# Token lists of a routed attention kernel: 32-row position codes, and three of eight head pairs listed inside the loop

**Trace summary.** The page is one execution under the profiler, slowest core; times in us unless marked ns, Lnnn a source line. Parts: engine busy times, 40 slices in busy tenths (PEclk is TensorE's granted clock), DMA queues, the critical chain, the costliest instruction groups (busy, mean ns, idle before and its releaser), DMA issues.

```text
span 582.8 us, 9547 instructions
## 1 busy us (share of the span) xinstructions
PE 454.2 (78%) x3285; PEld 224.6 (39%) x3286; DVE 390.3 (67%) x1042; ACT 310.8 (53%) x447; POOL 207.0 (36%) x282
## 2 busy tenths in 40 slices
PE   4765622868899999999999999999999972019993
PEld 4323522622233434324333333334333351018993
DVE  8789500278478879878878888788789745013661
ACT  3334000103468767767867868678787941006662
POOL 3100677111224143443534435434001101712886
PEclk9797555555689989989988999899899975559998
DMA  7544200004401001001001001000000020140331
GB/s 224 99 145 108 57 7 6 2 0 147 147 4 31 2 6 31 3 5 33 4 5 31 3 6 31 4 17 18 3 0 2 2 74 5 54 122 7 27 29 11
DMA packets 26347, 22.05 MB, mean 38 GB/s; under 512 B 6272, under 2 KB 22464, under 8 KB 26304
## 3 DMA queue, kind: packets, MB, share of 16 engines
q1 hardware_dynamic: 15632, 16.56, 9.4%
q0 software_dynamic: 7296, 2.96, 4.4%
q10 hardware_dynamic: 3376, 1.98, 1.8%
HBM read 12.89 MB, written 8.93 MB: 37 GB/s over the span
## 4 chain that ended last, share of the span: by engine, by line
PE 60%; DVE 15%; issue 9%; POOL 6%; DMA 3%; another core or an unknown queue 2%; ACT 2%; POOLq 0%; SPq 0%; DVEq 0%; ACTq 0%
PE OP L1402 17%; PE ST L1386 12%; PE SC L1344 6%; PE ST L1366 6%; DVE tile_max L1001 5%; POOL out L633 4%; PE SC L1342 4%; PE SC L1297 3%; DVE PR L867 2%; PE OP L1410 2%; POOL slots_dram L625 2%; DMA QS<-MT 2%; DMA KV<-slots_dram 1%; PE OP L1483 1%
## 5 line engine op out<-in xcount | busy, mean ns | idle before, releaser
L1001 DVE TENSOR_REDUCE tile_max<-SC 128x1 f32<-128x410 f32 (+1 forms) x512 | 271.3, 576 | 59.4 <-PE SC L1342 51.3
L726 ACT ACTIVATE PR<-ST 128x1024 f32<-128x1024 f32 (+1 forms) x224 | 208.7, 961 | 62.5 <-PE ST L1386 56.6
L539 POOL DMA_INDIRECT G<-kv_dram,idx x104 | 107.7, 1036 | 175.2 <-ACT PR L726 108.9
L1386 PE MATMUL ST<-QS,KT 51*128 51x512 bf16 (+1 forms) x416 | 109.5, 402 | 3.9 <-DMA QS<-MT 3.6
L1402 PE MATMUL OP<-PR,VS 128*32 128x512 f32 x768 | 109.7, 645 | 0.4 <-ACT PR L726 0.4
L1342 PE MATMUL SC<-KT,QS 48*128 48x410 bf16 x256 | 80.8, 371 | 1.8 <-ACT KT L692 1.0
L1344 PE MATMUL SC<-KT,QS 48*128 48x409 bf16 x128 | 47.3, 370 | 4.3 <-issue 0.8
L1386 PEld LDWEIGHTS ST<-QS,KT 51*128 51x128 bf16 (+1 forms) x416 | 29.2, 96 | 51.8 <-issue 37.1
L633 POOL DMA_INDIRECT out<-PR,owner x24 | 37.6, 1568 | 28.6 <-issue 27.7
L1346 PE MATMUL SC<-KT,QS 48*128 48x358 bf16 x128 | 43.3, 338 | 3.1 <-DVE tile_max L1001 2.2
L1366 PE MATMUL ST<-C,OS 128*128 128x32 f32 x248 | 39.7, 285 | 0.2
(11 more groups left out here) (240 smaller groups left out, 536.2 us busy)
## 6 DMA issues: line engine op xcount, KB each, us to landing
kv_dram<-KV SPq DMA_DIRECT2D x4, 512.0 KB, 2.9
WE<-in_w_fc SPq DMA_DIRECT2D x1, 2048.0 KB
WE<-in_w_proj SPq DMA_DIRECT2D x1, 2048.0 KB
G<-kv_dram,idx POOLq DMA_INDIRECT x104
slots_dram<-zeros ACTq DMA_DIRECT2D x1, 1548.0 KB, 10.6
KV<-slots_dram SPq DMA_DIRECT2D x1, 1548.0 KB, 7.6
q_parts_dram<-QP SPq DMA_DIRECT2D x3, 512.0 KB, 3.7
QS<-q_parts_dram SPq DMA_DIRECT2D x16, 96.0 KB
```

What stands on the lines that cost most here:

```text
L539: pool.indirect_dma_start(G[:, i % 2, slot_of(s), :], None, kv_dram, bass.IndirectOffsetOnAxis(ap=idx[:, i, s:s + 1].bitcast(U32), axis=0) ...
L726: nc.scalar.activation(PR[:, k, 0:cols], ST[:, (KSTEPS * n + k) % 2, 0:cols], ACT.Exp, scale=float(D) ** -0.5).then_inc(exp_done, 1)
L1001: v.tensor_reduce(tile_max[:, n % 2, at_col:at_col + 1], bank(RING_AT["unit", u])[:, 0:410 - f], AX.X, ALU.max).then_inc(s_reduced, 1)
L1386: last = mm(ST[:, at_step % 2, 512 * e:512 * e + 512], KT[rows, i % 2, P * tile:P * tile + P], QS[rows, i % 2, CHUNK * c:CHUNK * (c + 1)], ...
```

**Timings so far.**

| what | value |
|---|---|
| median of 3 runs | 581.48 us (580.05 to 585.22) |
| profiled execution, its own time | 584.61 us |
| its span | 582.8 us |
| TensorE matmul busy | 454.2 us, 78% |
| VectorE busy | 390.3 us, 67% |
| ScalarE busy | 310.8 us, 53% |
| GpSimd busy | 207.0 us, 36% |

**Task.**

```python
h1 = relu(h @ r_w1.T + r_b1)
routing_scores = sigmoid(sigmoid(h1 @ r_w2.T + r_b2))
k_keep = int(2048 * 0.4)                      # 819
_, top_idx = top_k(routing_scores.T, k_keep)  # per head
keep[head, top_idx] = True
w = softmax(where(keep, q @ k.T / sqrt(8), -1e30))
out = w @ v
x = x + ga * out
...
```

**Change tried.** A position is coded as 32 rows by 28 codes rather than 64 by 14, so the two heads of a pair share one matmul per token tile (56 columns of weights, 64 moving), and 16 matmuls make a pair's product instead of 32. The product is copied once instead of twice; it is turned by eight small matmuls instead of two. The lists of pairs 0 to 4 are made ahead of the loop, with columns made pair by pair on VectorE. Those of pairs 5, 6 and 7 are made in the loop: GpSimd makes the columns, VectorE the one-hots in steps 11, 15 and 19, TensorE the product in the same step between the scores of k = 3 and `turn_m`, and the turn to partitions one step later; ScalarE copies both, and GpSimd adds the row numbers.

```diff
-HALF = P // 2
-CODES = 2 * BLOCKS
+ROWS = 32
+GROUPS = P // ROWS
+CODES = GROUPS * BLOCKS
+AHEAD = 5
+LIST_BESIDE = {NQ * (i - 3) + 3: i for i in range(AHEAD, NP)}
...
         def tokens_of(i):
-            return SC[:, [0, 2][i % 2], 0:HALF], [OP[:, 0:STEPS], ST[:, 0, 0:STEPS]][i % 2]
+            if i >= AHEAD:
+                n = NQ * (i - 3) + 3
+                return (ST[0:2 * CODES, (KSTEPS * n + 3) % 2, 768:768 + 2 * ROWS],
+                        ST[:, (KSTEPS * (n + 1) + 3) % 2, 896:896 + STEPS])
+            return SC[0:2 * CODES, [0, 2][i % 2], 0:2 * ROWS], [OP[:, 0:STEPS], ST[:, 0, 0:STEPS]][i % 2]
...
-            sp.wait_ge(idx_ready, NP)
+            sp.wait_ge(columns_ready, AHEAD)
             for n, w_part in enumerate((w_fc, w_proj)):
...
+            def columns(i):
+                done = 3 * (i - AHEAD)
+                pool.wait_ge(idx_mm, i - AHEAD + 1)
+                pool.wait_ge(v_ready, i - 1)
...
+                nc.gpsimd.tensor_tensor(by_code_of, key_of[:, i, :, :].rearrange("p t (e a) -> p (t e) a", a=1)
...
+                nc.gpsimd.tensor_scalar(by_code_of, by_code_of, 0.0, None, ALU.is_equal).then_inc(columns_late, 1)
+                pool.wait_ge(columns_late, done + 2)
+                nc.gpsimd.tensor_tensor(by_tile, by_tile, token.rearrange("p (t c) -> p t c", c=1)
+                                        .to_broadcast([P, NT, 2 * CODES]), ALU.mult).then_inc(columns_late, 1)
+            def index(i):
+                pool.wait_ge(rows_copied, i - AHEAD + 1)
...
             for i in range(2, NP):
+                if AHEAD <= i + 1 < NP:
+                    columns(i + 1)
+                if i >= AHEAD:
+                    index(i)
+                    pool.wait_ge(idx_ready, i + 1)
+                elif i + 1 >= AHEAD:
+                    pool.wait_ge(columns_late, 3)
                 if i >= 3:
                     weighted(i - 3)
                 gathers(i)
...
+            def copy_codes(i):
                 act.wait_ge(idx_mm, i + 1)
                 if i >= 2:
                     act.wait_ge(row_mm, i - 1)
-                for e in range(2):
-                    rows = slice(32 * e, 32 * e + CODES)
-                    nc.scalar.activation(by_code[rows, i % 2, :], tokens_of(i)[0][rows, :], ACT.Copy)\
-                        .then_inc(code_copied, 1)
+                nc.scalar.activation(by_code[:, i % 2, :], tokens_of(i)[0], ACT.Copy).then_inc(code_copied, 1)
+            def copy_rows(i):
+                act.wait_ge(row_mm, i + 1)
...
+            for i in range(AHEAD):
+                copy_codes(i)
...
                     copy_ot(n - 1)
+                if n in LIST_BESIDE:
+                    copy_codes(LIST_BESIDE[n])
+                if n - 1 in LIST_BESIDE:
+                    copy_rows(LIST_BESIDE[n - 1])
                 weights(n, 4, 3)
...
-            columns(0, 2, 1)
-            onehot(0)
-            columns(2, 4, 2)
-            onehot(1)
-            index(0)
-            columns(4, H, 3)
-            for i in range(2, NP):
+            for i in range(AHEAD):
+                columns(i)
                 onehot(i)
-                index(i - 1)
-            index(NP - 1)
+                if i >= 1:
+                    index(i - 1)
+            index(AHEAD - 1)
...
-                units(min(first, NU), min(first + 10, NU))
+                units(min(first, NU), min(first + 3, NU))
+                if n in LIST_BESIDE:
+                    onehot(LIST_BESIDE[n])
+                units(min(first + 3, NU), min(first + 10, NU))
...
-                for e in range(2):
-                    for t in range(NT):
-                        last = mm(tokens_of(i)[0][32 * e:32 * e + CODES, :], B1[:, 2 * i + e, t, :], A1[:, i % 2, e, :, t],
-                                  start=(t == 0), stop=(t == NT - 1), skip_group_check=True)
+                for t in range(NT):
+                    last = mm(tokens_of(i)[0], B1[:, i % AHEAD, t, :, :].rearrange("p e c -> p (e c)"), A1[:, i % 2, :, :, t],
+                              start=(t == 0), stop=(t == NT - 1), skip_group_check=True)
...
-                for hi in range(2):
-                    last = mm(tokens_of(i)[1][HALF * hi:HALF * (hi + 1), :], by_code[:, i % 2, :], to_row[0:64, hi, :],
-                              start=True, stop=True)
+                for w in range(GROUPS):
+                    for e in range(2):
+                        last = mm(tokens_of(i)[1][ROWS * w:ROWS * (w + 1), :], by_code[:, i % 2, ROWS * e:ROWS * (e + 1)],
+                                  to_row[0:2 * CODES, e, w, :], start=(e == 0), stop=(e == 1))
...
-            for i in range(NP):
+            for i in range(AHEAD):
                 index_mm(i)
                 row_to_partition(i)
...
-                    pe.wait_ge(idx_ready, NP)
+                    pe.wait_ge(idx_ready, AHEAD)
...
+                    if k == 5 and n in LIST_BESIDE:
+                        pe.wait_ge(code_copied, LIST_BESIDE[n] + 1)
+                    if k == 5 and n - 1 in LIST_BESIDE:
+                        pe.wait_ge(rows_copied, LIST_BESIDE[n - 1] - AHEAD + 1)
...
                             turn_o(n - 1, (2, 3))
+                        if n in LIST_BESIDE:
+                            index_mm(LIST_BESIDE[n])
+                        if n - 1 in LIST_BESIDE:
+                            row_to_partition(LIST_BESIDE[n - 1])
                         if n + 1 < NCH:
                             turn_m(n + 1)
```

More of the change, by code:

```diff
@@ L108, in constants @@
     cols["before"] = (p[:, None] % H == p[None, :] % H) & (p[:, None] // H < p[None, :] // H)
-    cols["place"] = np.broadcast_to(np.arange(HALF), (P, HALF))
+    cols["place"] = np.broadcast_to(np.arange(ROWS), (P, ROWS))
     u, js = np.arange(NT) // CHUNKS, np.arange(NT) % CHUNKS
@@ L112, in constants @@
     cols["code"] = np.broadcast_to(np.arange(CODES), (P, CODES))
-    to_row = np.zeros((P, 2, STEPS))
+    to_row = np.zeros((P, 2, GROUPS, STEPS))
     for e in range(2):
         for c in range(CODES):
-            to_row[32 * e + c, c % 2, 6 * e + c // 2] = 1
+            to_row[CODES * e + c, e, c % GROUPS, 6 * e + c // GROUPS] = 1
     cols["to_row"] = to_row.reshape(P, -1)
@@ L211, in build @@
         lo_of = sb("lo_of", [P, H, NT], FP16)
-        key_of = sb("key_of", [P, H, NT], FP16)
-        place16 = sb("place16", [P, HALF, NT], FP16)
+        key_of = sb("key_of", [P, NP, NT, 2], FP16)
+        place16 = sb("place16", [P, ROWS, NT], FP16)
         ABUF = sb("ABUF", [P, 2112])
[L215 to L219, removed]
+        A1 = ABUF[:, 0:1024].bitcast(FP16).rearrange("p (b e q t) -> p b e q t", b=2, e=2, q=ROWS)
+        B0 = WE.rearrange("p n c -> p (n c)")[:, 0:AHEAD * NT * CODES].bitcast(FP16)\
+            .rearrange("p (i t e c) -> p i t e c", i=AHEAD, t=NT, e=2)
+        by_code = sb("by_code", [2 * CODES, 2, 2 * ROWS])
+        rows16 = sb("rows16", [P, STEPS])
+        B1 = sb("B1", [P, AHEAD, NT, 2, CODES], FP16)
         idx = sb("idx", [P, NP, STEPS], I32)
@@ L369, in build @@
         idx_mm = sem("idx_mm")
+        columns_late = sem("columns_late")
+        rows_copied = sem("rows_copied")
+        row_sum = sem("row_sum")
         row_mm = sem("row_mm")
@@ L446, in _ @@
             sp.wait_ge(qparts_out, 16 * PARTS)
-            sp.wait_ge(qs_zero, 3)
+            sp.wait_ge(qs_zero, 2)
             def load_q(i):
@@ L523, in _ @@
             nc.gpsimd.tensor_copy(place16[:, :, :], cc("place").rearrange("p (q a) -> p q a", a=1)
-                                  .to_broadcast([P, HALF, NT])).then_inc(place_ready, 1)
+                                  .to_broadcast([P, ROWS, NT])).then_inc(place_ready, 1)
             pool.wait_ge(place_ready, 1)
@@ L606, in _ @@
             prep_v(1)
-            for i in range(2, NP):
+            def columns(i):
+                done = 3 * (i - AHEAD)
+                pool.wait_ge(idx_mm, i - AHEAD + 1)
+                pool.wait_ge(v_ready, i - 1)
+                by_code_of = B1[:, i % AHEAD].rearrange("p t e c -> p (t e) c")
+                by_tile = B1[:, i % AHEAD].rearrange("p t e c -> p t (e c)")
+                shape = [P, NT * 2, CODES]
+                nc.gpsimd.tensor_tensor(by_code_of, key_of[:, i, :, :].rearrange("p t (e a) -> p (t e) a", a=1)
+                                        .to_broadcast(shape),
+                                        cc("code").rearrange("p (h c) -> p h c", h=1).to_broadcast(shape),
+                                        ALU.subtract).then_inc(columns_late, 1)
+                pool.wait_ge(columns_late, done + 1)
+                nc.gpsimd.tensor_scalar(by_code_of, by_code_of, 0.0, None, ALU.is_equal).then_inc(columns_late, 1)
[4 more added lines that the diff above has]
+                pool.wait_ge(rows_copied, i - AHEAD + 1)
+                pool.wait_ge(v_ready, i)
+                if i + 1 < NP:
+                    pool.wait_ge(columns_late, 3 * (i + 1 - AHEAD + 1))
```

(77 more changed lines are left out.)

**Estimate beforehand.** It took a TensorE, ScalarE and VectorE chain to bound the front and a nearly full TensorE the loop. Saving 32 us ahead and losing 7 inside gave net 25 us, hence 557 us, range 545 to 570.

**Outcome.** Change in run time: -3.7%.

The changed kernel takes 561.99 us (median of 10 runs, 556.58 to 567.72) against 581.35 us before (578.77 to 585.22). The ratio is 0.9633, 95% interval 0.9595 to 0.9672: faster by 3.7%. The ratio leaves out executions that lay over 1.5% above the fastest of the same kernel, so it is a little lower than the quotient of the two medians. The profiled execution of the kernel after took 559.42 us (span 557.6), that of the kernel before 584.61 us (span 582.8).

The account below looks back on a forecast made before the run.

Parts of the forecast that it names:

- 32 us gained ahead of the loop: Lists ahead of the loop: fewer pairs, cheaper pairs, columns cut by pair and fewer stalls together save 32 us.
- Three pairs off the chain, 12.9 us: Chain ahead of the loop: three pairs fewer at 4.3 us each save 12.9 us.
- Five pairs cheaper by 0.75 us each, because the row turn grows by 1.2 us: Lists ahead: fewer index matmuls save 1.7 us, one copy 0.22, sixteen row passes cost about 1.2; 3.8 us together.
- Columns in one piece, some 4 us: VectorE ahead of the loop: twelve heads' columns, 2 x 2.9 us, cut by pair, hide behind TensorE, saving some 4 us.
- Half of 21 us of gaps saved: ScalarE's copies during the gathers: with five copies instead of sixteen, stalls come later in its work; 11 us saved, an estimate.
- 7 us lost in the loop, 2.3 us a pair on a full TensorE: Loop: each late pair adds 32 TensorE passes at 0.05 to 0.1 us, nearly all exposed; about 2.3 us each, 7 together.
- GpSimd's columns and VectorE's one-hots fit into idle time: Loop: the late pairs' columns on GpSimd and one-hots on VectorE (0.69 us) fit into those engines' idle time.
- The way to slower, each step waiting out a further step for its maximum rows: Loop: index matmuls ahead of the maxima's turn delay six steps by some 9 us each; about 610 us, slower chance 0.03.

**Why the prediction was right, and where its terms were off.**

The forecast was 557 us, range 545 to 570, from 32 us gained ahead of the loop and 7 lost in it. The measured 561.99 us lies in the range. The direction and the two parts, a gain ahead of the loop and a smaller loss in it, were right. Both terms were too small, and their errors mostly cancelled; that the sum came so close is in part luck, for the reason given for one of the largest terms, the gaps, is refuted below.

The main cause of the measured outcome: the lists ahead of the loop end at 72.30 us instead of 116.02, which brings the first exponential 35.7 us earlier, and the three lists inside the loop give some 15.7 us back. (In the two profiled executions some 5 us more come from a higher granted clock in the loop's first steps, which no run ties to the change.) With the late lists left out (earlier lists copied in their place) the kernel took 543.28 us, and the loop, measured from the first to the last copy of the maxima, 314.56 us instead of 330.29. With all eight lists ahead in the new form it took 550.13 us: the front was 5.3 us later, the loop 15.4 us shorter. So the form with 32 rows by 28 codes, together with columns made pair by pair, is what made the kernel faster, and the move of three pairs into the loop made it slower by 9 to 12 us (by ratios to the kernel before and by medians).

Point by point:

- *Three pairs off the chain, 12.9 us.* Right at the old price of a pair, 4.30 us. In the new form a pair takes only 2.73 us, and the move itself saved 5.3 us at the front.
- *Five pairs cheaper by 0.75 us each, because the row turn grows by 1.2 us.* Mis-sized. The sixteen small passes took 0.43 us against 0.39 for four before; the step took a pass at the rate of a full matmul (0.1 us), though each moves 13 columns. The 16 matmuls fewer saved 1.4 us (3.38 to 2.0) where 1.7 was put. A pair got cheaper by 1.57 us (4.30 to 2.73).
- *Columns in one piece, some 4 us.* Right: 3.85 us.
- *Half of 21 us of gaps saved.* Mis-sized: 21.4 us of gaps stood between the lists before, and little of it was left after (one gap of 2.2 us in the chain). The reason given, that ScalarE with fewer copies would reach its stall later, is refuted: the kernel before with one copy a pair kept 19.8 us of gaps. What the runs show instead: with the gathers held until the lists were ready, every pair followed the last in 4.30 us, so the gaps need gathers running; and with 17 matmuls a pair instead of 32, 16.9 us of gaps remained, all between 75 us and the end of the gathers near 99 us. The changed kernel's lists end at 72.30 us, ahead of that stretch. Why the gathers hold the other engines there is open, and so is why the new form with all eight pairs ahead ran from 71 to 81 us with hardly a gap. The loading of code is no explanation of the second gap (87.60 to 102.17 us): from 74.5 to 106 us the trace of the kernel before has packets of the gathers' queue alone, and none that brings instructions:

```profile
q0 software_dynamic: 640, 0.16, 6.7%
```

- *The first exponential follows the lists.* Unsaid, and not quite so: of 43.3 us at the first raw score 35.7 were left at the first exponential, because the raw scores now run beside the gathers. VectorE's timeline of the kernel after, while they run:

```profile
77.16 5.50 DVE L1052 TENSOR_REDUCE tile_max<-SC 128x1 f32<-128x410 f32 x11 [0.68 <-PE SC L1399]
...
91.66 0.58 DVE L1052 TENSOR_REDUCE tile_max<-SC 128x1 f32<-128x410 f32 x1 [0.82 <-PE SC L1399]
93.09 0.58 DVE L1052 TENSOR_REDUCE tile_max<-SC 128x1 f32<-128x409 f32 x1 [0.84 <-PE SC L1404]
94.50 0.58 DVE L1052 TENSOR_REDUCE tile_max<-SC 128x1 f32<-128x410 f32 x1 [0.83 <-PE SC L1399]
```

  The first eleven maxima still come every 0.5 us, though gathers run; from 90 to 95 us they come every 1.4 us, and every 0.5 us again once the last gather is through. Before, they began after the gathers.
- *7 us lost in the loop, 2.3 us a pair on a full TensorE.* The passes were sized right (1.98 us of product and 0.26 of turn, 6.7 us for three pairs), but not what goes with them: the loop lost 15.7 us. The steps with a product took 14.08, 14.19 and 13.50 us, and 9.85, 9.48 and 9.48 without late lists. With one matmul instead of sixteen in the late product, in the kernel that already left out the late columns, the time fell from 556.37 to 546.97 us: 9.4 us for 5.6 us of matmuls. Two things go with the passes. While the product runs in one block, ScalarE waits about 3.1 us for the next maxima, against 0.86 in most steps; yet of the 15.7 us TensorE was idle only 2.9 (it was busy 313.3 us of the loop, 300.5 without late lists). And its other matmuls took some 6 us longer: the granted clock was 0.88, 0.88 and 0.97 in the three product steps, and 1.00 in the same steps without late lists. No run separates the clock from the waits, and none shows why it fell there.
- *GpSimd's columns and VectorE's one-hots fit into idle time.* As far as the traces go, yes: the columns are 5.9 us a pair, and the loop took 330.4 us without them, 330.3 with them. The one-hot (0.60 us) stands on the chain of waits in the third product step, but with the product cut to one matmul the three steps took 28.81 us, one-hots included, as long as without late lists.
- *The way to slower, each step waiting out a further step for its maximum rows.* It did not happen: TensorE's matmuls of the scores waited 3.1 us in all for those rows, against 3.6 before.

**What to carry to other kernels.**

Work moved off a front chain into a loop whose busiest engine is full can cost more than its own length; here a product put in as one block cost about twice its own 1.98 us. Look at what the other engines wait for during that block and at the granted clock of the step, and run the variant with the new form and the old place before keeping the move. Price tiny matmuls from a row of tiny matmuls, not from the mean of large ones. A gap for which the profile names no reason is worth a run that holds back the transfers beside it; here that run tied 21.4 of the front's 43.7 us to the gathers, although holding them did not shorten the kernel (583.58 us).

**What the runs showed of the hardware.**

While GpSimd issued its gathers back to back (one every 1.3 us), the exchanges of the other engines slowed for part of the time: before, the lists stood still some 10 us at a time from 72 us on, and after, maxima came every 1.4 instead of every 0.5 us from 90 to 95 us. It was not so all the time: eleven maxima from 77.16 us on took 5.50 us beside the gathers. With the gathers held the same lists ran without a gap. The mechanism is not shown.

The gathers themselves were slowed at their start. GpSimd's timeline of the kernel before, the first three of them:

```profile
61.84 2.95 POOL L539 DMA_INDIRECT G<-kv_dram,idx  x1 [44.30 <-DVE idx L949]
65.09 2.50 POOL L539 DMA_INDIRECT G<-kv_dram,idx  x1 [0.31 <-issue]
67.90 1.01 POOL L539 DMA_INDIRECT G<-kv_dram,idx  x1 [0.30 <-issue]
```

The first two start while VectorE runs its two column operations (60.75 to 63.70 and 63.73 to 66.69 us); with columns in pieces of 1.1 us a gather beside them took 1.10 to 1.86 us, alone 1.00. The Trainium skill, page "SBUF — State Buffer", section "SBUF: two separate sides", says that a VectorE operation with two inputs in SBUF and a GpSimd operation that reads SBUF shut each other out, and that whichever starts first keeps the shared ports to its end. This trace agrees in part: the first two gathers, which read `idx`, end 1.09 and 0.90 us after the column operation in which they started. But the third, which starts beside a one-hot operation with two inputs in SBUF (67.89 us), took 1.01 us and was not held.
